# First 1x1 convolution of a fused conv block as seven block products for two units of 448 columns, in place of eight

## The diff under test

Units become 56 pixels (448 columns), 56 of them, and two neighbouring units a and b form a pair. With w1 cut into blocks A11, A12, A21, A22 (half of the input channels by half of the hidden channels) and x of the pair into B11, B21 (unit a) and B12, B22 (unit b), conv1 of the pair is a 2x2 block matrix product. It is now formed from seven block products (Strassen's scheme in Winograd's form) instead of eight. Four of the seven take sums of weight blocks, made once by GpSimd; four take sums of x blocks, made for each pair by VectorE in `t_sum` and then split as x was. The partial results are put together in PSUM (a product is added onto a bank that holds an earlier one), by ScalarE (`begin_*`) and by VectorE (`add_*`). The centre tap of the depthwise kernel moves from VectorE to ScalarE (`center`). TensorE's order in a pair is two products, conv2 of the earlier pair's unit a, five products, conv2 of the earlier pair's unit b. ScalarE may write the split input of a product once the product two before it is done. The ring still has four units.

```diff
-    SPAN = 64
+    SPAN = 56
     COLS = T * SPAN
     UNITS = CLIPS * HW // SPAN
-    PAIRS = KB // 2
     RING = 4
+
+
+    PAIRS = UNITS // 2
+    KH, MH = KB // 2, MB // 2
+    PRODUCTS = 7
+    A12_B21, A11_B11, S3_T3, S2_T2, A22_T4, S1_T1, S4_B22 = range(PRODUCTS)
...
+        b_hi = sb("b_hi", [P, 2, KH, COLS], f32r)
+        b_lo = sb("b_lo", [P, 2, KH, COLS], f32r)
+        t_sum = sb("t_sum", [P, KH, COLS])
...
+        D11, D21, D22, D12, Y_A, Y_B = range(6)
...
+        w_ps = [ctx.enter_context(nc.psum_tensor(f"w_ps{c}", [P, 512], f32)) for c in range(MH)]
+        z_ps = [ctx.enter_context(nc.psum_tensor(f"z_ps{c}", [P, 512], f32)) for c in range(MH)]
...
+        Y_OF = {D11: Y_A, D21: Y_B, D22: Y_A, D12: Y_B}
+        M_OF = {D11: 0, D21: MH, D22: MH, D12: 0}
...
+            sp.wait_ge(w_lo_ready, 9)
...
             for u in range(UNITS):
-                for j in range(PAIRS):
+                for j in range(KB // 2):
                     store(u, j)
                 if u + RING < UNITS:
-                    for j in range(PAIRS):
+                    for j in range(KB // 2):
                         sp.wait_ge(out_stored[u % RING][j], 16 * moved(u))
-                        load_pair(u + RING, j)
+                        load(u + RING, j)
             for u in range(UNITS - RING, UNITS):
-                for j in range(PAIRS):
+                for j in range(KB // 2):
...
+            nc.gpsimd.tensor_tensor(S3, A11, A21, ALU.subtract).then_inc(sums_ready, 1)
...
+            def product(p, i, banks, free, freed, adds=False):
+
+                g = PRODUCTS * p + i
+                for c in range(MH):
+                    if freed >= 0:
+                        pe.wait_ge(free, freed + c + 1)
+                    for k in range(KH):
+                        if c == 0 and k % 2 == 0:
+                            pe.wait_ge(b_lo_ready, 2 * g + k // 2 + 1)
+                            if p == 0:
+                                pe.wait_ge(w_lo_ready, 2 * i + k // 2 + 1 if i < 2 else 3 + i)
+                        hi, lo = wc_hi[:, i, k, c, :], wc_lo[:, i, k, c, :]
+                        bh, bl = b_hi[:, g % 2, k, :], b_lo[:, g % 2, k, :]
+                        o = banks[c][:, 0:COLS]
+                        nc.tensor.matmul(o, hi, bh, start=(k == 0 and not adds), stop=False, skip_group_check=adds)
+                        nc.tensor.matmul(o, hi, bl, start=False, stop=False, skip_group_check=adds)
+                        last = nc.tensor.matmul(o, lo, bh, start=False, stop=(k == KH - 1), skip_group_check=adds)
+                    last.then_inc(product_done, 1)
...
-            conv1(0)
-            for u in range(UNITS - 2):
-                conv1(u + 1)
-                conv2(u)
-            conv1_last(UNITS - 1)
+            for p in range(PAIRS):
+                product(p, A12_B21, w_ps, y12_done, MH * (p - 1))
+                product(p, A11_B11, z_ps, y12_begun, MH * (p - 1))
+                if p > 0:
+                    conv2(2 * p - 2)
+                product(p, S3_T3, w_ps, y11_begun, MH * p)
+                product(p, S2_T2, z_ps, y11_done, MH * p, adds=True)
+                product(p, A22_T4, w_ps, y22_begun, MH * p, adds=True)
+                product(p, S1_T1, z_ps, y21_begun, MH * p, adds=True)
+                product(p, S4_B22, w_ps, y21_done, MH * p)
+                if p > 0:
+                    conv2(2 * p - 1)
             conv2(UNITS - 2)
-            conv2(UNITS - 1, d_hi=last_hi, d_lo=last_lo)
+            conv2(UNITS - 1)
...
+            def split_b(p, i, h, b):
+                g = PRODUCTS * p + i
+                if g >= 2:
+                    act.wait_ge(product_done, MH * (g - 1))
+                nc.scalar.activation(b_hi[:, g % 2, half(h), :], b, ACT.Copy).then_inc(b_hi_ready, 1)
+
+            def split_x(p, i, h):
+                u, j = {A12_B21: (2 * p, 2 + h), A11_B11: (2 * p, h), S4_B22: (2 * p + 1, 2 + h)}[i]
+                act.wait_ge(x_loaded[u % RING][j], 16 * moved(u))
+                split_b(p, i, h, x_of(u, 2 * j, 2 * j + 2))
+
+            def split_t(p, i, h):
+                act.wait_ge(t_ready, 8 * p + 2 * (i - S3_T3) + h + 1)
+                split_b(p, i, h, t_sum[:, half(h), :])
+
+            def begin_y11(p, c):
+                act.wait_ge(product_done, MH * (PRODUCTS * p + A12_B21) + c + 1)
+                if p > 0:
+                    act.wait_ge(sides_done[D22], SIDES * p)
+                nc.scalar.activation(yd[:, Y_A, c, :], w_ps[c][:, 0:COLS], ACT.Identity,
+                                     bias=b1_t[:, c:c + 1]).then_inc(y11_begun, 1)
...
+            def begin_y22(p, c):
+                act.wait_ge(product_done, MH * (PRODUCTS * p + S3_T3) + c + 1)
+                act.wait_ge(sides_done[D11], SIDES * (p + 1))
+                nc.scalar.activation(yd[:, Y_A, c, :], w_ps[c][:, 0:COLS], ACT.Identity,
+                                     bias=b1_t[:, MH + c:MH + c + 1]).then_inc(y22_begun, 1)
...
+            def center(p, q, c, y_done):
+                act.wait_ge(y_done, MH * p + c + 1)
+                if p > 0:
+                    act.wait_ge(d_lo_ready, 2 * MB * p - MB if q in (D11, D21) else 2 * MB * p)
+                m = M_OF[q] + c
+                nc.scalar.activation(yd[:, q, c, :], yd[:, Y_OF[q], c, :], ACT.Identity, bias=bias[:, m:m + 1],
+                                     scale=taps[:, m, MID:MID + 1]).then_inc(center_done[q], 1)
+
+            def split_d(u, m):
+                q = place_of(u, m)
+                act.wait_ge(sides_done[q], SIDES * (u // 2) + SIDES - 1 + m % MH)
+                if m == 0:
+                    if u == UNITS - 2:
+                        act.wait_ge(product_done, MH * (PRODUCTS * (PAIRS - 1) + S1_T1 + 1))
+                    elif u == UNITS - 1:
+                        act.wait_ge(o_done, KB * (u - 1))
+                    elif u > 0:
+                        act.wait_ge(o_done, KB * u)
+                nc.scalar.activation(d_of(u)[0][:, m, :], yd[:, q, m % MH, :], ACT.Copy).then_inc(d_hi_ready, 1)
...
+            def split_b(p, i, h):
+                g = PRODUCTS * p + i
+                of = {A12_B21: x_of(2 * p, KH + 2 * h, KH + 2 * h + 2),
+                      A11_B11: x_of(2 * p, 2 * h, 2 * h + 2),
+                      S4_B22: x_of(2 * p + 1, KH + 2 * h, KH + 2 * h + 2)}
+                b = of[i] if i in of else t_sum[:, half(h), :]
+                dve.wait_ge(b_hi_ready, 2 * g + h + 1)
+                nc.vector.tensor_tensor(b_lo[:, g % 2, half(h), :], b, b_hi[:, g % 2, half(h), :].bitcast(f32),
+                                        ALU.subtract).then_inc(b_lo_ready, 1)
+
+            def sum_t(p, i, h):
+
+                a, b = 2 * p, 2 * p + 1
+                b11, b21 = x_of(a, 2 * h, 2 * h + 2), x_of(a, KH + 2 * h, KH + 2 * h + 2)
+                b12, b22 = x_of(b, 2 * h, 2 * h + 2), x_of(b, KH + 2 * h, KH + 2 * h + 2)
+                t = t_sum[:, half(h), :]
+                if i == S3_T3:
+                    dve.wait_ge(x_loaded[b % RING][h], 16 * moved(b))
+                    dve.wait_ge(x_loaded[b % RING][2 + h], 16 * moved(b))
+                    if p > 0:
+                        dve.wait_ge(b_lo_ready, 2 * (PRODUCTS * (p - 1) + S1_T1) + h + 1)
+                else:
+                    dve.wait_ge(b_lo_ready, 2 * (PRODUCTS * p + i - 1) + h + 1)
+                left, right, op = {S3_T3: (b22, b12, ALU.subtract), S2_T2: (t, b11, ALU.add),
+                                   A22_T4: (t, b21, ALU.subtract), S1_T1: (b12, b11, ALU.subtract)}[i]
+                nc.vector.tensor_tensor(t, left, right, op).then_inc(t_ready, 1)
+
+            def add_y(p, q, c, i, bank, begun, done):
+
+                dve.wait_ge(product_done, MH * (PRODUCTS * p + i) + c + 1)
+                dve.wait_ge(begun, MH * p + c + 1)
+                y = yd[:, Y_OF[q], c, :]
+                nc.vector.tensor_tensor(y, bank[c][:, 0:COLS], y, ALU.add).then_inc(done, 1)
...
+            def side(p, q, n):
+
+                tap = SIDE_TAPS[n]
+                shift = (tap - MID) * SPAN
+                to = slice(max(0, -shift), COLS - max(0, shift))
+                of = slice(max(0, shift), COLS - max(0, -shift))
+                for c in range(MH):
+                    if n == 0:
+                        dve.wait_ge(center_done[q], MH * p + c + 1)
+                    else:
+                        dve.wait_ge(sides_done[q], SIDES * p + MH * (n - 1) + c + 1)
+                    m = M_OF[q] + c
+                    d = yd[:, q, c, to]
+                    nc.vector.scalar_tensor_tensor(d, yd[:, Y_OF[q], c, of], taps[:, m, tap:tap + 1], d,
+                                                   ALU.mult, ALU.add).then_inc(sides_done[q], 1)
...
+            for p in range(PAIRS):
+                first, last = p == 0, p == PAIRS - 1
+                a, b = 2 * p - 2, 2 * p - 1
+                if not first:
+                    side(p - 1, D12, 2)
```

(291 more changed lines are left out.)

262 lines of the change are left out of this document (91 added, 171 removed).

## The computation

```python
y = jnp.einsum('nchw,oc->nohw', x, w1[:, :, 0, 0]) + b1[None, :, None, None]      # conv1
z = y.reshape(B, T, IC, H, W).transpose(0, 3, 4, 2, 1).reshape(B * H * W, IC, T, 1)
out = _dwconv_t(z, wb1, bb1) + _dwconv_t(z, wb2, bb2) + _dwconv_t(z, wb3, bb3) + _dwconv_t(z, wb4, bb4)
out = out.reshape(B, H, W, IC, T).transpose(0, 4, 3, 1, 2).reshape(BT, IC, H, W)
out = jnp.einsum('nihw,oi->nohw', out, w2[:, :, 0, 0]) + b2[None, :, None, None]  # conv2
return x + out
```

## Baseline

| what | value |
|---|---|
| time, median of 3 runs | 2154.4 us (2154.16 to 2154.97) |
| the profiled execution's own time | 2154.01 us |
| its span in the profile | 2152.1 us |
| TensorE matmul (PE) | 2137.3 us busy, 99% of the span, 9408 matmuls |
| TensorE weight load (PEld) | 1768.4 us busy, 82%, 9408 loads |
| VectorE (DVE) | 1349.7 us busy, 63% |
| ScalarE (ACT) | 454.1 us busy, 21% |
| DMA packets of x and the output (queue q1) | 1066688, which took 66.9% of 16 engines' span |
| chain that ended last | PE 98%, DVE 1% |
| granted TensorE clock | 0.999 of full speed |

### Profiler output for the unedited kernel

The page is one execution under the profiler, slowest core; times in us unless marked ns, Lnnn a source line. Parts: engine busy times, 40 slices in busy tenths (PEclk is TensorE's granted clock), DMA queues, the critical chain, the costliest instruction groups (busy, mean ns, idle before and its releaser), DMA issues.

```text
span 2152.1 us, 23257 instructions
## 1 busy us (share of the span) xinstructions
PE 2137.3 (99%) x9408; PEld 1768.4 (82%) x9408; DVE 1349.7 (63%) x2168; ACT 454.1 (21%) x605; POOL 12.1 (1%) x14
## 2 busy tenths in 40 slices
PE   7999999999999999999999999999999999999999
PEld 6888888888888888888888888888888888888887
DVE  6766556655666566656665566556665666566654
ACT  4312221122112221212122212221122212221210
POOL 2000000000000000000000000000000000000000
PEclk9999999999999999999999999999999999999999
DMA  8647758495685948858497474965868468674723
GB/s 197 119 97 93 118 83 93 97 95 107 89 97 99 107 86 93 101 107 89 94 91 124 79 96 95 91 110 91 95 103 103 89 93 105 101 89 93 98 40 79
DMA packets 1066939, 211.31 MB, mean 98 GB/s; under 512 B 1065296, under 2 KB 1065296, under 8 KB 1066832
## 3 DMA queue, kind: packets, MB, share of 16 engines
q1 hardware_dynamic: 1066688, 209.78, 66.9%
q10 hardware_dynamic: 144, 0.05, 0.0%
HBM read 107.00 MB, written 102.76 MB: 97 GB/s over the span
## 4 chain that ended last, share of the span: by engine, by line
PE 98%; DVE 1%; ACT 0%; DMA 0%; issue 0%; SPq 0%; ACTq 0%
PE o_ps L229 17%; PE o_ps L230 17%; PE o_ps L228 17%; PE y_ps L189 16%; PE y_ps L190 16%; PE y_ps L191 16%; DVE yd L353 0%; DVE yd L343 0%; DMA xs<-x_dram 0%; DVE x_lo L334 0%; ACT yd L273 0%; DVE d_lo L359 0%; ACT x_hi L264 0%; DVE xs L365 0%; DVE x_lo L329 0%
## 5 line engine op out<-in xcount | busy, mean ns | idle before, releaser
L353 DVE SCALAR_TENSOR_TENSOR yd<-yd,params 128x448 f32<-128x448 f32 (+2 forms) x1176 | 654.8, 611 | 0.0
L189 PE MATMUL y_ps<-x_hi,w_hi 128*128 128x512 f32 x1568 | 611.9, 390 | 11.0 <-DVE x_lo L329 6.8
L190 PE MATMUL y_ps<-x_lo,w_hi 128*128 128x512 f32 x1568 | 611.7, 390 | 0.0
L191 PE MATMUL y_ps<-x_hi,w_lo 128*128 128x512 f32 x1568 | 611.4, 390 | 0.0
L228 PE MATMUL o_ps<-d_hi,w_hi 128*128 128x512 f32 x1536 | 597.5, 389 | 0.0
L229 PE MATMUL o_ps<-d_lo,w_hi 128*128 128x512 f32 x1536 | 597.5, 389 | 0.0
L230 PE MATMUL o_ps<-d_hi,w_lo 128*128 128x512 f32 x1536 | 597.5, 389 | 0.0
L334 DVE TENSOR_TENSOR x_lo<-xs,x_hi 128x1024 fp32r<-128x1024 f32 x192 | 234.6, 1223 | 548.0 <-ACT x_hi L264 548.0
L365 DVE SCALAR_TENSOR_TENSOR xs<-o_ps,params,xs 128x512 f32<-128x512 f32 x392 | 291.9, 745 | 118.3 <-PE o_ps L230 118.3
L189 PEld LDWEIGHTS y_ps<-x_hi,w_hi 128*128 128x128 f32 x1568 | 295.3, 188 | 73.3 <-DVE x_lo L329 6.7
L191 PEld LDWEIGHTS y_ps<-x_hi,w_lo 128*128 128x128 f32 x1568 | 295.3, 188 | 61.4
(11 more groups left out here) (21 smaller groups left out, 74.4 us busy)
## 6 DMA issues: line engine op xcount, KB each, us to landing
xs<-x_dram SPq DMA_DIRECT2D x272, 256.0 KB, 5.3
out_dram<-xs SPq DMA_DIRECT2D x272, 256.0 KB, 4.4
xs<-x_dram SPq DMA_DIRECT2D x16, 240.0 KB, 4.1
out_dram<-xs SPq DMA_DIRECT2D x16, 240.0 KB, 5.5
xs<-x_dram SPq DMA_DIRECT2D x16, 224.0 KB, 4.3
out_dram<-xs SPq DMA_DIRECT2D x16, 224.0 KB, 5.7
xs<-x_dram SPq DMA_DIRECT2D x16, 208.0 KB, 4.1
out_dram<-xs SPq DMA_DIRECT2D x16, 208.0 KB, 5.9
```

What stands on the lines that cost most here:

```text
L189: nc.tensor.matmul(y, hi, x_hi[:, k, :], start=(k == 0), stop=False)
L190: nc.tensor.matmul(y, hi, x_lo[:, k, :], start=False, stop=False)
L191: last = nc.tensor.matmul(y, lo, x_hi[:, k, :], start=False, stop=(k == KB - 1))
L353: nc.vector.scalar_tensor_tensor(d, yd[:, i, of], taps[:, i, tap:tap + 1], d, ALU.mult, ALU.add).then_inc(tap_done, 1)
```

## Forecast, written ahead of the run

TensorE was taken to set the time: 2015 us of matmuls + 16 us kept from the span before + 20 us of VectorE's wait reaching TensorE + 15 us for the first pair = 2066 us, range 2032 to 2120.

## Timing with the edit

Slower: a run takes 3.1% more time than it did.

The changed kernel takes 2221.1 us (median of four executions, 2216.0 to 2225.0) against 2154.3 us before: a ratio of 1.0309, with a 95% interval of 1.0296 to 1.0321. It is 3.1% slower. The profiled execution took 2218.5 us, with a span of 2216.6 us.

The account below looks back on a forecast made before the run.

Parts of the forecast that it names:

- The stream of matmuls: TensorE, whole run: 10080 matmuls of 448 columns at 0.199 to 0.200 us, about 2015 us, 72 us a pair.
- VectorE's work: VectorE, each pair: splits, sums, side taps and output sums cost 67 us against TensorE's 72.
- VectorE's wait for the loads: VectorE, first sum of x: place free 9.6 us earlier, loads take 15 us, so about 5 us standing each pair.
- What of that wait reaches TensorE: TensorE, each pair: VectorE's 67 + 5 makes 72, so only a little passes on, 0.7 us a pair, 20 us.
- Start and end: Outside the steady stream: 16 us of span beyond the matmuls stay; the first pair costs some 15 us more.
- the way to a slower kernel: VectorE's order passes the whole load wait to TensorE: 77 us a pair, about 2190 us; chance of slower 0.08.

## Afterwards

### Why the prediction was wrong

The prediction was a gain of 88 us, to 2066 us; the kernel lost 67, at 2221 us. The main cause is that TensorE, which had no stops in steady state before, stops 84 us after the first 100 us and runs at half clock behind the longest stops, some 100 us in all. The stops come from x: the load of a pair's second unit goes into a ring place that the second 1x1 convolution (conv2) of an earlier pair has only just given up, VectorE's sum of x waits for that load, and the output sums that free TensorE's PSUM banks stand behind the sum in VectorE's order. With a fifth place in the ring and VectorE's order and work as they were, TensorE's idle time between records after the first 100 us went from 77 us to 0.6. Two executions of that run took 2101 and 2103 us, 2.4% under the kernel before, and two 2141 us, 0.6% under it. To make room it leaves out the low part of w2, so it shows the cause and is no kernel to use. Step by step:

- **The stream of matmuls: right in kind, mis-sized.** The prediction put 10080 matmuls of 448 columns at 0.199 to 0.200 us, 2015 us. On the average they start 0.2044 us apart, 2060 us: 45 us more. The saving on the stream is 72 us, not 117. The kernel before with units of 448 columns and no other change to its arithmetic went from 2154 to 2201 us, at 0.2027 us a matmul. The narrower unit by itself thus gives away 47 us, where the product that is left out (672 matmuls) saves 136 at that step.
- **VectorE's work: right.** 67 us for each pair was forecast, and 1812.8 us for 28 pairs is 64.7. In the run with five places VectorE did the same work, at 85% busy, and TensorE did not stop for it in steady state.
- **VectorE's wait for the loads: right where units lie in one clip.** Forecast was 5 us in each pair, from loads that take 15 us to issue and land (16.05 us before, scaled by the columns, is 14, which would have made it 4.4). Without the four longest the trace has 132 us in 22 pairs, 6.0 each. Four pairs wait 15 to 16 us; they follow a unit that lies across two clips, with 16 stores to issue in 24.8 us where 8 take about 16. The prediction had no term for those.
- **What of that wait reaches TensorE: the step that failed.** The prediction added VectorE's work and wait for a pair, found 72 us beside TensorE's 72, and let 0.7 us a pair through, 20 us in all. A sum over the pair says nothing about where in the order the wait stands. It stands right before the first output sums of conv2, which has four PSUM banks for its output, so conv2 stops after its fourth group of matmuls whatever slack the pair has elsewhere. TensorE itself takes the waiting sum only in the product behind that conv2, whose 96 matmuls are about 20 us (an estimate from the step of 0.2044 us). TensorE lost 84 us in stops, 69 of them in conv2, and about 15.5 in half clock behind them. With two output sums moved ahead of the waiting sum, and every transfer and amount of work as it was, the stops fell to 44 us and the kernel to 2168 us: the place in the order, and not the amount of work, made 40 of the 84 us. That is still 0.6% slower than the kernel before.
- **Start and end: mis-sized.** 16 + 15 us were forecast; the trace has 9.7 us before the first matmul, 32 of stops in the first 100 us, about 10 in half clock and 5.0 at the end, 57 in all.

The sum of the measured terms, 2060 + 84 + 15.5 + 57, is 2216.5 us, the span of the trace. Against the forecast the stops and their clock are 80 us more, the stream 45, the start 26. The prediction did name the way to a slower kernel, the wait for the loads passed on through VectorE's order, with 2190 us; it gave it 8 in 100.

No kernel of seven products that keeps the low part of w2 was faster than the one of eight in these runs; an order of VectorE, or a use of SBUF, that removes all the stops and keeps it was not tried. What also stays open is why some stretches have matmuls 0.2067 us apart and others 0.2027.

### What to carry to other kernels

When a change adds to an engine that works in order, find its first wait in each round and list what stands behind it that another engine needs; the sum of work and wait over a round does not tell whether the other engine stops. When two units are taken at a time, a ring that was deep enough for one at a time can be too shallow: count from the last read of a place to the first use of its next content, and compare it with the time that stores and loads take to issue and land. Where a cheaper scheme needs a narrower tile, measure the tile by itself first.

### What the runs showed of the hardware

The step between matmuls has a part beyond its columns at 2.4 GHz that does not shrink with them: 0.2267 us at 512 columns is 13 ns more than the columns, 0.1784 at 392 is 15, and at 448 it is 16 or 20 (0.2027 or 0.2067); the figures at 512 and 392 are of the kernel before, as it was and with units of 392 columns. At 448 columns the changed kernel's trace has both levels: 0.2067 from 126 to 200 us, 0.2027 from 436 to 509, 0.2067 from 2063 on. A level lasts for long stretches; some changes lie at a stop, others inside a stretch without one, as at 200 us. What sets it was not found. The Trainium skill, "TensorE: Matmul & The Clock Gate", section "Wait — 56ns, not 53.3ns?", gives a fixed part of about 2.5 ns for back-to-back matmuls; in these streams, where each matmul has its own weight load, the measured 13 to 20 ns decide.

The clock fell with long stops. In the changed kernel's trace TensorE stood 10.09 us until 806.27 us; from there to 811.98 the granted clock was 0.51 of full speed, the lower of its two levels (1.2 and 2.4 GHz), and matmuls started 0.37 us apart. Then it was 1.00 again:

```profile
806.27:811.98 5.71, 5.71 (x16) 5.09 (x17) 5.71 (x8) 0.80 (x2) 0.00 (x0) 0.51 0.64 101
812.00:818.00 6.00, 6.00 (x31) 5.46 (x30) 6.00 (x10) 1.42 (x2) 0.00 (x0) 1.00 0.43 94
```

The columns are the stretch, its length, the busy time of PE, PEld, DVE, ACT and POOL, the granted clock, the DMA share and GB/s. The steps at half clock behind each of the four longest stops (8.4 to 10.1 us) cost 2.3 to 2.6 us on top of its length. The Trainium skill, "TensorE: Matmul & The Clock Gate", section "HAM oscillation — how this bites in real kernels", tells of waits for transfers that put the clock back to half; the trace agrees, with 0.51 behind a stop that goes back to a late load by way of VectorE.
